# A four-layer graph network: seams between stages, table flushes on the sync queue, edge attributes split later

**Profiler page.** One profiled execution on the slowest core, in us unless ns is written; L12 is line 12 of the kernel. 1 busy time (PEld: TensorE's weight loads), 2 busy tenths in 40 slices (PEclk: granted clock), 3 DMA queues, 4 the chain that ended last, 5 costly groups with the idle time before them and its releaser, 6 DMA issues. The chain is left out here.

```text
span 2871.4 us, 48388 instructions
## 1 busy us (share of the span) xinstructions
PE 1868.0 (65%) x12113; PEld 1302.1 (45%) x12113; DVE 1794.9 (63%) x4264; ACT 915.3 (32%) x1705; POOL 1434.4 (50%) x1413
## 2 busy tenths in 40 slices
PE   1599988993425666666549999634444444399973
PEld 1478767872323343434325555322222222289971
DVE  5677777773665767676565341326666666467767
ACT  1365556540222333333026768310000000011101
POOL 2477777750027777777220000037777777344442
PEclk9655666555765656566569999765555555555555
DMA  3443434434012222222436657064444444133320
GB/s 106 134 116 113 117 112 118 113 89 137 0 30 57 57 57 57 57 57 57 136 129 190 189 165 228 23 126 118 117 118 117 117 117 118 58 114 110 116 69 23
DMA packets 194019, 293.02 MB, mean 102 GB/s; under 512 B 83383, under 2 KB 132914, under 8 KB 193702
## 3 DMA queue, kind: packets, MB, share of 16 engines
q1 hardware_dynamic: 124742, 161.59, 18.6%
q0 software_dynamic: 46592, 109.98, 14.7%
q10 hardware_dynamic: 22624, 20.71, 2.2%
HBM read 224.20 MB, written 67.93 MB: 102 GB/s over the span
## 5 line engine op out<-in xcount | busy, mean ns | idle before, releaser
L519 POOL DMA_INDIRECT rows<-row_table,idx x416 | 397.9, 956 | 145.3 <-issue 132.1
L519 POOL DMA_INDIRECT rows<-h_table,idx x416 | 399.5, 960 | 136.3 <-issue 125.0
L519 POOL DMA_INDIRECT kv<-kv_table,idx x416 | 393.5, 946 | 146.6 <-issue 141.7
L633 PE MATMUL ps_a<-key_hot,low_hot 128*128 128x396 bf16 (+1 forms) x832 | 327.3, 574 | 171.7 <-DVE grid L642 171.7
L1261 PE MATMUL ps<-t,counts 128*128 128x384 bf16 x1875 | 310.8, 330 | 24.8 <-DVE t L1274 18.7
L633 PEld LDWEIGHTS ps_a<-key_hot,low_hot 128*128 128x128 bf16 x832 | 107.9, 141 | 337.1 <-DVE grid L642 191.4
L1238 ACT ACTIVATE counts<-raw,scale 128x2560 bf16<-128x2560 uint8 (+1 forms) x105 | 228.6, 2197 | 94.4 <-PE ps L1261 89.9
L619 ACT ACTIVATE apart<-iota_lo,lows 128x128 f32<-128x128 f32 x832 | 254.4, 388 | 3.4
L1261 PEld LDWEIGHTS ps<-t,counts 128*128 128x128 bf16 x1875 | 184.8, 99 | 151.3 <-issue 25.8
L609 DVE TENSOR_SCALAR key_hot<-iota,keys 128x396 bf16<-128x396 int16 (+1 forms) x832 | 240.6, 360 | 13.1 <-DVE keys L604 0.2
L1477 PE MATMUL ps_m<-tagged_t,spread 76*128 76x512 bf16 x312 | 151.7, 625 | 103.5 <-ACT tagged_t L1442 66.1
(11 more groups left out here) (311 smaller groups left out, 3134.2 us busy)
## 6 DMA issues: line engine op xcount, KB each, us to landing
raw<-a_bytes SPq DMA_DIRECT2D x90, 640.0 KB, 3.9
spill<-rows SPq DMA_DIRECT2D x52, 528.0 KB
rows<-spill SPq DMA_DIRECT2D x52, 528.0 KB, 3.7
a_bytes<-grid ACTq DMA_DIRECT2D x6, 1792.0 KB, 14.8
a_bytes<-grid ACTq DMA_DIRECT2D x6, 1408.0 KB, 12.7
kv<-kv_table,idx POOLq DMA_INDIRECT x416
rows<-row_table,idx POOLq DMA_INDIRECT x416
rows<-h_table,idx POOLq DMA_INDIRECT x416
```

The costliest lines, as they stand in the source:

```text
L519: pool.indirect_dma_start(rows[:, j, :], None, table, bass.IndirectOffsetOnAxis(idx[:, j:j + 1], 0)).then_inc(rows_in, 16)
L633: last = pe.matmul(a.ps[u][:, 0:a.width], a.low_hot[k][:, (u * QE + j) * P:(u * QE + j + 1) * P], a.key_hot[k][u][:, j, :], start=j == 0, ...
```

**Timings so far.**

| | before |
|---|---|
| time, median of 3 (us) | 2868.71 (2867.09 to 2872.12) |
| profiled execution: time / span (us) | 2873.14 / 2871.4 |
| busy: PE, DVE, POOL, ACT (us) | 1868.0, 1794.9, 1434.4, 915.3 |
| gathers in the three edge layers, each x416 (us busy) | 397.9, 399.5, 393.5 |
| `prepare`, first to last record (us) | 0 to 39 |
| attention edges (us) | 89 to 651 |
| attention nodes (us) | 651 to 696 |

**Task.**

```python
h = relu(layernorm(x));  x = x + attention(h, src, dst, ...)      # K[src]*Q[dst], exp, weighted sum of V[src] by dst, MLP
h = relu(layernorm(x));  x = x + mean(h, src, dst, edge_attr_3)   # leaky(W1 [h[src], attr]), mean by dst, W2
h = relu(layernorm(x));  x = x + chebyshev(h, edge_index, deg)    # three sparse products T_k, four weight matrices
h = relu(layernorm(x));  x = x + relation(h, src, dst, type)      # attention by edge type
```

**Change tried.** Six edits at the borders of blocks.

- The split of the edge attributes (load, eight POOL operations, 18 stores) leaves `prepare` and goes into `attention_nodes`.
- In `attention_edges` and `mean_edges` DVE gives its credits first and sets the window bases ahead of the memsets; SP loads indices without waiting for the keys. To find room, `off` shares the buffer `apart`, with two more waits on ACT.
- In `attention_nodes` the flush is issued by SP, behind the loads and the stores of the split, and the maximum of `z` is taken first instead of last.
- In `mean_nodes` the flush is issued by SP.
- Seven of the ten weight loads of the first `add_rows` go into `attention_nodes`; the other three go to ACT's queue, and DVE no longer waits for them there.
- The Chebyshev weights are loaded in the mean layer's `project`.

```diff
@@ -172,11 +172,8 @@
         zero = mem.sb("zero", [P, P])
-        attr, attr_left = mem.sb("attr", [P, 3 * EP // P]), mem.sb("attr_left", [P, 3 * EP // P])
-        attr_parts = mem.sb("attr_parts", [P, PARTS, 3 * EP // P], BF16)
-        w_e, w_left, w_parts = mem.sb("w_e", [3, P]), mem.sb("w_left", [3, P]), mem.sb("w_parts", [3, PARTS, P], BF16)
...
@@ -205,13 +200,6 @@
             sp.dma_start(d["type_row"].rearrange("(a e) -> a e", e=4 * P), type_row[:, :]).then_inc(stored, 16)
             sp.wait_ge(key_done, 1)
             sp.dma_start(d["key"], key_i[:, :]).then_inc(stored, 16)
-            sp.wait_ge(attr_split, 8)
-            for i in range(PARTS):
-                for j in range(PARTS):
-                    n = 3 * (i * PARTS + j)
-                    sp.dma_start(d["attr_parts"][n * EP:(n + 3) * EP].rearrange("(p k) -> p k", p=P), attr_parts[:, i, :]).then_inc(parts_out, 16)
-                    sp.dma_start(r.w_e[n:n + 3, :], w_parts[:, j, :]).then_inc(parts_out, 16)
-            sp.wait_ge(parts_out, 16 * 2 * PARTS * PARTS)
...
@@ -222,13 +210,6 @@
                           allow_small_or_imprecise_dtypes=True).then_inc(iotas, 1)
             pool.iota(iota_p[:, :], [[0, 1]], base=0, channel_multiplier=1,
                       allow_small_or_imprecise_dtypes=True).then_inc(iotas, 1)
-            pool.wait_ge(attr_in, 32)
-            link = chain(pool, attr_split)
-            for whole, left, parts in ((attr, attr_left, attr_parts), (w_e, w_left, w_parts)):
-                link(pool.tensor_copy(parts[:, 0, :], whole[:, :]))
-                link(pool.tensor_tensor(left[:, :], whole[:, :], parts[:, 0, :], ALU.subtract))
-                link(pool.tensor_copy(parts[:, 1, :], left[:, :]))
-                link(pool.tensor_tensor(parts[:, 2, :], left[:, :], parts[:, 1, :], ALU.subtract))
 
         @block.vector
         def _(dve):
@@ -560,7 +541,6 @@
 
 def start_keys(dve, r, a, link):
 
-    dve.tensor_copy(a.base[:, :], r.quad_lo[:, :])
     link(dve.tensor_copy(a.rel[:, :], r.quad_rel[:, :]))
     set_keys(dve, r, a, link)
 
@@ -659,7 +639,7 @@
         quad_row = mem.two("quad_row", [QV, G * P], I16)
-        off = mem.sb("off", [QV, G * P])
+        off = a.apart[0:QV, :]
...
@@ -685,8 +665,6 @@
 
         @block.sync
         def _(sp):
-            sp.wait_ge(a.moved, 1)
-
             def load(m, k, pair, step, q):
...
@@ -695,6 +673,8 @@
                 sp.dma_start(idx[k][:, :], d["src"][:, bass.ds(m * G, G)]).then_inc(idx_in[k], 16)
                 sp.wait_ge(hot_t_done, free(step))
                 sp.dma_start(quad_row[k][:, :], d["quad_rel"][bass.ds(m * (G * P), G * P)].partition_broadcast(QV)).then_inc(quad_in[k], 16)
+                if isinstance(m, int):
+                    sp.wait_ge(a.moved, 1)
                 bases = load_bases(nc, sp, mybir.EngineType.SP, a.base, m)
                 sp.wait_ge(look_done, free(step))
                 for u in range(2):
@@ -713,16 +693,22 @@
 
         @block.vector
         def _(dve):
+            for semaphore in (hot_done, prod_done, sum_done, clip_done, msg_done, a.key_in, a.key_done):
+                dve.sem_inc(semaphore, 2)
+            for semaphore in (z_added, sum_added, a.adj_added):
+                dve.sem_inc(semaphore, 4)
+            dve.tensor_copy(a.base[:, :], r.quad_lo[:, :]).then_inc(cleared, 1)
+            dve.wait_ge(rung_set, 1)
+            dve.tensor_scalar(neg_rung[:, :], rung[:, :], -1.0, None, ALU.mult).then_inc(cleared, 1)
+            dve.wait_ge(cleared, 2)
+            dve.sem_inc(a.moved, 1)
             for k in range(2):
                 dve.memset(weight[k][:, :, H0:Z0], 1.0).then_inc(ones_set, 1)
+            dve.tensor_copy(window, r.iota_q[:, :]).then_inc(cleared, 1)
+            start_keys(dve, r, a, chain(dve, a.order))
             dve.memset(r.acc[:, :], 0.0).then_inc(cleared, 1)
             dve.memset(r.z[:, :], 0.0).then_inc(cleared, 1)
-            dve.tensor_copy(window, r.iota_q[:, :]).then_inc(cleared, 1)
-            dve.wait_ge(rung_set, 1)
-            dve.tensor_scalar(neg_rung[:, :], rung[:, :], -1.0, None, ALU.mult).then_inc(cleared, 1)
-            start_keys(dve, r, a, chain(dve, a.order))
-            dve.wait_ge(cleared, 4)
-            dve.sem_inc(a.moved, 1)
+            dve.wait_ge(cleared, 5)
 
             def make_hot(m, k, pair, step, q):
                 dve.wait_ge(seg_done, free(step))
...
@@ -764,28 +750,26 @@
                 dve.wait_ge(reset_done, n + 1)
                 dve.tensor_scalar(neg_rung[:, :], neg_rung[:, :], float(-QV), None, ALU.add).then_inc(cleared, 1)
                 move_keys(dve, r, a, chain_from(dve, a.order, n * MOVE_STEPS + (KEY_STEPS + 1)))
-                dve.wait_ge(cleared, n + 5)
+                dve.wait_ge(cleared, n + 6)
                 dve.sem_inc(a.moved, 1)
-            dve.sem_inc(z_added, 4)
-            dve.sem_inc(sum_added, 4)
-            dve.sem_inc(a.adj_added, 4)
-            passes_loop(dve, r, (hot_done, prod_done, sum_done, clip_done, msg_done, a.key_in, a.key_done),
-                        [(1, messages), (1, make_hot), (2, accumulate), (0, keys)], next_pass)
+            passes_loop(dve, r, (), [(1, messages), (1, make_hot), (2, accumulate), (0, keys)], next_pass)
 
         @block.scalar
         def _(act):
+            act.wait_ge(a.moved, 1)
             act.wait_ge(ones_set, 2)
-            act.wait_ge(a.moved, 1)
 
...
-                act.activation(off[:, :], quad_row[k][:, :], ACT.Square, bias=neg_rung[:, :]).then_inc(off_done, 1)
+                act.wait_ge(a.low_done, prev_done(step))
+                act.activation(off, quad_row[k][:, :], ACT.Square, bias=neg_rung[:, :]).then_inc(off_done, 1)
                 act.wait_ge(off_done, done(step))
...
             def lows(m, k, pair, step, q):
+                act.wait_ge(hot_t_done, done(step))
                 low_hot(act, r, a, m, k, step)
...
@@ -826,17 +810,21 @@
-def attention_nodes(nc, d, r):
+def attention_nodes(nc, d, r, load):
...
@@ -849,6 +837,13 @@
             pool.wait_ge(made, 2)
             pool.affine_select(out=head_rows[:, :], in_=head_rows[:, :], compare_op=ALU.is_ge, fill=0.0, base=P // H0 - 1,
                                pattern=[[-1, P]], channel_multiplier=P // H0).then_inc(made, 1)
+            pool.wait_ge(attr_in, 32)
+            link = chain(pool, attr_split)
+            for whole, left, parts in ((attr, attr_left, attr_parts), (w_e, w_left, w_parts)):
+                link(pool.tensor_copy(parts[:, 0, :], whole[:, :]))
+                link(pool.tensor_tensor(left[:, :], whole[:, :], parts[:, 0, :], ALU.subtract))
+                link(pool.tensor_copy(parts[:, 1, :], left[:, :]))
+                link(pool.tensor_tensor(parts[:, 2, :], left[:, :], parts[:, 1, :], ALU.subtract))
 
         @block.tensor
         def _(pe):
@@ -878,6 +873,10 @@
         @block.vector
         def _(dve):
             link = chain(dve, order)
+            link(dve.tensor_reduce(most[:, 0:1], r.z[0:Z0, 0:NP], AX.X, ALU.max))
+            link(dve.tensor_scalar(most[:, 1:2], most[:, 0:1], 255.5, 1.0, ALU.is_gt, ALU.add))
+            link(dve.tensor_copy(most_i[:, :], most[:, 1:2]))
+            dve.sem_inc(most_done, 1)
...
@@ -890,21 +889,28 @@
                 dve.tensor_tensor(r.acc[:, lo:lo + width], r.acc[:, lo:lo + width], ps_h[n % 2][:, 0:width], ALU.mult).then_inc(attn_done, 1)
             dve.wait_ge(root_done, 1)
-            link(dve.tensor_reduce(most[:, 0:1], r.z[0:Z0, 0:NP], AX.X, ALU.max))
-            link(dve.tensor_scalar(most[:, 1:2], most[:, 0:1], 255.5, 1.0, ALU.is_gt, ALU.add))
-            link(dve.tensor_copy(most_i[:, :], most[:, 1:2]))
-            dve.sem_inc(most_done, 1)
 
         @block.sync
         def _(sp):
+            sp.dma_start(attr[:, :], d["edge_attr"].rearrange("(p k) -> p k", p=P)).then_inc(attr_in, 16)
+            sp.dma_start(w_e[:, :], d["l1_w1"][P:P + 3, :]).then_inc(attr_in, 16)
+            for to, of in load:
+                sp.dma_start(to, of).then_inc(weights_in, 16)
+            sp.wait_ge(attr_split, 8)
+            for i in range(PARTS):
+                for j in range(PARTS):
+                    n = 3 * (i * PARTS + j)
+                    sp.dma_start(d["attr_parts"][n * EP:(n + 3) * EP].rearrange("(p k) -> p k", p=P), attr_parts[:, i, :]).then_inc(parts_out, 16)
+                    sp.dma_start(r.w_e[n:n + 3, :], w_parts[:, j, :]).then_inc(parts_out, 16)
+            flush(sp, d, r, 0, SPLIT)
+            sp.wait_ge(parts_out, 16 * 2 * PARTS * PARTS)
+            sp.wait_ge(weights_in, 16 * len(load))
             sp.wait_ge(most_done, 1)
             sp.dma_start(r.rounds[0:1, 0:1], most_i[H0:Z0, :]).then_inc(rounds_in, 16)
             sp.wait_ge(rounds_in, 16)
 
         @block.scalar
         def _(act):
-            flush(act, d, r, 0, SPLIT)
-
             def copy_back(n):
                 lo, width = chunks()[n]
                 act.wait_ge(back, n + 1)
@@ -954,17 +960,17 @@
```

(74 more changed lines are left out.)

**Predicted.** At these seams the kernel is bound by what each block waits for last, not by an engine's work. The terms 9 + 10.5 + 6 + 2 - 7 sum to 20.5 us, giving 2848 us, between 2834 and 2860.

**Outcome.** The kernel now needs 0.64% less time.

The changed kernel takes 2848.41 us (median of 5 runs, 2846.69 to 2857.40) against 2868.71 before (5 runs, 2867.09 to 2872.12): a ratio of 0.9936, 95% interval 0.9919 to 0.9954, or 20.3 us less. That is 0.6 per cent, small but clear of the noise. Measured again beside the experiments it took 2855.02 us against 2870.62, ratio 0.9950 (0.9933 to 0.9967), or 15.6 us less. The profiled execution took 2846.69 us with a span of 2845.0.

A forecast was written before the change was run, and what follows sets the result against it.

The forecast's parts named there:

- The edge blocks' openings: Starts of the attention's and mean's edge blocks: earlier first gathers save 10.5 us, one memset fewer before keys 6 us.
- The preparation: Preparation block: without the split's 18 stores it ends with DVE, 7.4 us earlier, and faster DVE operations make it 9.
- The Chebyshev weights: Chebyshev's weight load leaves the path while a longer load enters the mean's projection: 2 us net gain.
- The attention's node block: Attention's node block: SP becomes last, ending near 712, 16 us later; less 9 us of weight wait, loses 7 us.
- 9 us of weight wait: Ahead of the add behind the attention's node block: 9 us of the wait for weights vanish.
- the terms 15 + 11 + 22 + 10: SP's serial chain in the attention's node block: loads and split, 18 stores, flush issues, tiny rounds load, in us.
- The tiny load of the number of rounds behind the flush: End of SP's chain in the attention's node block: the rounds load drains behind the flush, about 10 us.
- The prediction's way to a slower kernel: DVE's memsets keep edge loops from starting earlier, serial SP chain costs 25 us, not 7: about 2876 us; slower 0.04.

**Why the prediction came out where it did.**

The change makes the kernel 20.3 us faster (15.6 in a second set of runs) mainly because the gathers of two edge blocks start earlier. With the new openings alone (credits and window bases first, indices loaded at once, memsets later) the kernel took 2854.78 us against 2870.62: 15.8 us less, where the whole change gave 15.6 in the same runs. Everything else the change does comes close to cancelling out.

- **The edge blocks' openings.** The prediction gave 10.5 us to the attention's and 6 us to the mean's, on the ground that the loop is paced by the gathers and keeps an early start. The first gathers came 10.6 and 6.4 us sooner behind their block's start, and with the openings alone the attention's loop from the first gather on took 548.3 us, against 548.0 before. This step held in size. For the mean's block its reason fell short: it named one memset fewer ahead of the keys, which is 2.83 us; the index load came 6.5 us sooner behind the block's start because it no longer waits for the operations on the keys either. And the mean's loop with short gathers took 549.8 to 553.4 us against 550.4 before, so up to 3 us of its part may go back.
- **The preparation.** It was to lose 9 us, 7.4 from the stores that it waits for and the rest from DVE operations stretched while POOL splits. It lost 10.1 us, 7.1 of them the wait and 3.0 DVE's own operations. The step held.
- **The Chebyshev weights.** 2 us net were foreseen. The projection and what stands ahead of it shortened by 4.3 us, of which 1.7 us are the matmuls themselves (23.42 to 21.70 us), and the mean's projection lengthened by 0.4. The sign was right, the size foreseen was half of the 3.9 measured.
- **The attention's node block: mis-sized by 8 us.** It was to lose 7 us: SP's serial chain 16 us longer than the old one, less 9 us of weight wait. SP's chain is indeed what the block ends on, 54 us, with DVE idle for 29. But the terms 15 + 11 + 22 + 10 (loads and split, 18 stores, flush issues, the tiny load behind them) were each a little large (14.1, 10.8, 21.5 and 7.8 measured), and their sum of 58 would have ended the block near 709, not at 712 as written; and from the end of the block to the next projection 10.1 us went (14.2 to 4.1), not 9. From the block's start to the next projection it gained 1.2 us. The tiny load of the number of rounds behind the flush did wait, as foreseen: the next block began 7.8 us after its issue started, with the DMA engines still moving 252 GB/s, against 2.0 us before, when nothing was queued ahead of it. The Trainium skill, DMA: Bandwidth & Descriptors, section "Queues, rings and completion order", says that each DMA engine takes the descriptors of a ring in order; the trace agrees with that. No run here separates waiting in the queue from sharing the busy engines.
- **What the prediction had no term for: the gathers.** It took their pace, about 1.25 us, as given. In the changed kernel every gather is 11 ns longer at the median (955 to 957 ns against 944 to 946), in the two edge blocks and in the untouched relation layer, 1248 times. It comes with taking the split out of the preparation: with eight small POOL operations of the same kinds put there, 944 to 946 ns are back and the kernel takes 2837.64 us, against 2855.41 in the same runs for the changed kernel with three unused semaphores more, which kept its 955 to 957 ns. It costs 9.9 us by the loops in the traces of the kernel before and the changed one (3.5, 3.0 and 3.5 us longer in the attention's, mean's and relation's), 13.7 us by 11 ns x 1248, and 17.8 us by the times of that last pair, of which not all has a shown cause. Why the order of POOL's operations acts on its gathers is not shown.

That the time fell on the forecast is thus partly luck: the node block and the projections came out some 10 us better than the terms, and the gathers took back about as much or more. By the same two traces these terms add up to 22 us, where the profiled spans differ by 26.4; the rest is not assigned. The prediction's way to a slower kernel (edge loops that start no earlier, a node block that loses 25 us instead of 7) was also summed wrongly: its terms give about 2883 us and not 2876.

The move of the split, taken alone, is a loss. With the split back in the preparation and all else as changed the kernel took 2828.15 us, 26.9 us below the changed kernel: the preparation grew by 9.6 us, the node block shrank from 53.9 to 33.1 us, and the gathers were short again. So the other five edits without this one gain 42.5 us over the kernel before, where the whole change gains 15.6 in the same runs. In the preparation the split cost the wait for its stores; in the node block it stands ahead of the flush on the queue that the block ends on, and costs twice that.

The flush on the sync engine is worth little as it stands. With the attention's flush back on ACT the kernel took 2851.14 us against 2855.02, intervals that cover each other. The flush then runs beside the split's stores, both on the same DMA engines (busy share 1.07 at 394 GB/s), its issues stretch from 21.5 to 33.66 us, and ACT's copies wait for them: the block takes 51.9 us in place of 53.9. In the mean's node block the same move changed nothing (29.5 us either way). Without the split in the attention's node block it looks better: that block took 33.1 us with the flush on SP, against 45.5 us in the kernel before with it on ACT, of which the maximum of `z`, moved to the front, accounts for 3.8. That the rest is the flush is argued from these traces; no run moved it alone there. The Trainium skill, DMA: Bandwidth & Descriptors, section "Issuing engines are not separate DMA queues", says that transfers started by different engines end up on the same 16 DMA engines and interleave; this trace agrees. The same section of the Trainium skill calls the time that it takes to initiate a DMA "usually small relative to the DMA itself"; that differs here, where seven issues held ACT for 33.66 us.

**What to carry to other kernels.**

Where a loop is paced by one engine from its first step on, look at what stands between the barrier and that first step: credits, index loads and bases first, memsets behind them, is a gain that such a loop can keep: the attention's kept all of its 10.6 us. Before work moves into another block, ask which queue that block ends on and put nothing ahead of it there; the block that loses the work gains once, the one that takes it may lose twice. And compare the rows of code that was not touched: an 11 ns shift in an operation repeated 1248 times was worth some 14 us here, most of what the whole change gained.

**What the runs showed of the hardware that was not expected.**

- The length of an indirect DMA on POOL went with what POOL had run ahead of the first one: 944 to 946 ns at the median in four kernels that run eight casts and subtractions in the preparation, 955 to 957 in four profiled executions without them there, in all three layers that gather. The size of those operations did not matter (1248 columns or 8), and three more semaphores changed nothing. Running the same eight behind the attention's loop did not shorten the gathers of the mean and relation layers, though as many POOL operations (443) stood ahead of the mean's first gather as in the kernel before. By what means is not shown.
- Issuing a large strided store was not short. Seven stores of up to 1408 KB held the issuing engine for 21.5 us, during which the DMA engines' busy share was 1.00 at 341 GB/s, and for 33.66 us when other transfers shared the engines.
- A projection of the same 50 matmuls took 21.70 us at a granted clock of 1.00, the level of 2.4 GHz, where PE had idled 0.80 us ahead of it, and 23.42 us at a mean of 0.93 where PE had idled 3.38 us for the weights.
